# ScalarE writes each state of an LSTM and an RNN to its place, and the RNN's input projection is spread over 14 steps

**Trace summary.** One profiled execution on the slowest core, in us unless ns is written; L12 is line 12 of the kernel. 1 busy time (PEld: TensorE's weight loads), 2 busy tenths in 40 slices (PEclk: granted clock), 3 DMA queues, 4 the chain that ended last, 5 costly groups with the idle time before them and its releaser, 6 DMA issues. The chain is left out here.

```text
span 5221.5 us, 133011 instructions
## 1 busy us (share of the span) xinstructions
PE 4100.2 (79%) x52578; PEld 2623.7 (50%) x52578; DVE 2328.6 (45%) x7144; ACT 1531.7 (29%) x4871; POOL 1137.2 (22%) x1718
## 2 busy tenths in 40 slices
PE   6556488888888477888588888888887777498988
PEld 4433277777777333363244444444445665154544
DVE  4488433333333356621565556555653222333333
ACT  1112233333333233311333333333332232222222
POOL 0012500000000022100133333333332233222222
PEclk9789655555555599969799999999997555699999
DMA  3010000000000200000100000000000000000000
GB/s 97 0 47 25 17 4 4 3 3 4 4 3 4 62 22 14 17 23 0 37 1 1 1 1 1 1 1 1 1 1 5 0 0 22 30 4 8 4 8 8
DMA packets 75782, 63.87 MB, mean 12 GB/s; under 512 B 47194, under 2 KB 68131, under 8 KB 74728
## 3 DMA queue, kind: packets, MB, share of 16 engines
q1 hardware_dynamic: 75368, 57.60, 3.7%
HBM read 52.15 MB, written 5.44 MB: 11 GB/s over the span
## 5 line engine op out<-in xcount | busy, mean ns | idle before, releaser
L632 PE MATMUL banks<-hp,whp 128*128 128x8 f16 x24576 | 740.0, 168 | 192.4 <-DVE hp L689 146.6
L632 PEld LDWEIGHTS banks<-hp,whp 128*128 128x128 f16 x24576 | 696.0, 104 | 273.5 <-DVE hp L689 224.7
L875 DVE CUSTOM_DVE_ANT_0 att_sp<-att_sp,att_mask 128x132 f32<-128x132 f32 (+4 forms) x660 | 271.7, 458 | 363.8 <-PE att_sp L776 361.8
L762 PE MATMUL att_proj<-att_hT,att_w 128*128 128x512 f16 x1608 | 373.3, 381 | 55.5 <-POOL att_hT L1013 43.9
L808 PE MATMUL att_acc<-att_PT,att_V 128*128 128x512 f32 (+4 forms) x1300 | 386.7, 419 | 11.5 <-POOL att_PT L1004 11.5
L1447 PE MATMUL rnn_banks<-rnn_hp,rnn_whp 128*128 128x8 f16 x6144 | 277.7, 171 | 106.7 <-ACT rnn_hp L1459 105.9
L995 POOL TENSOR_TENSOR att_ab<-att_ab 128x512 f32<-128x512 f32 x134 | 170.0, 1269 | 671.7 <-DVE att_ab L858 671.7
L1447 PEld LDWEIGHTS rnn_banks<-rnn_hp,rnn_whp 128*128 128x128 f16 x6144 | 238.8, 107 | 140.9 <-ACT rnn_hp L1459 138.3
L684 DVE SCALAR_TENSOR_TENSOR carry<-ig 128x16 f32<-128x16 f32 x512 | 93.4, 182 | 469.8 <-ACT ig L655 469.8
L655 ACT ACTIVATE ig<-banks 128x32 f32<-128x32 f32 x512 | 101.2, 198 | 649.4 <-PE banks L632 649.4
L762 PEld LDWEIGHTS att_proj<-att_hT,att_w 128*128 128x128 f16 x1608 | 145.8, 97 | 244.2 <-issue 75.8
(11 more groups left out here) (447 smaller groups left out, 7298.6 us busy)
## 6 DMA issues: line engine op xcount, KB each, us to landing
edge_cb<-cols_scratch SPq DMA_DIRECT2D x16, 512.0 KB, 3.6
gen_w<-in_L_cond_W_dram SPq DMA_DIRECT2D x2, 3072.0 KB
mod_xn<-in_x_dram SPq DMA_DIRECT2D x8, 512.0 KB
XT<-in_xT_dram SPq DMA_DIRECT2D x1, 4096.0 KB
out_dram<-exp_ob SPq DMA_DIRECT2D x8, 512.0 KB, 2.9
attw_st<-in_L_attn_w_qkvT_dram SPq DMA_DIRECT2D x6, 512.0 KB
sel_wst<-in_L_ffn_Wq_dram SPq DMA_DIRECT2D x40, 64.0 KB
sel_wst<-in_L_ffn_Wk_dram SPq DMA_DIRECT2D x40, 64.0 KB
```

What stands on the lines that cost most here:

```text
L632: last=nc.tensor.matmul(out, whp[:,wpart,k,col:col+128], hp[:,k,hpart], start=False,stop=True,skip_group_check=True)
L762: last=nc.tensor.matmul(pj[:,b_,:],c_.w_of(n)[:,wpart,k,col:col+P],h_of(n)[:,xpart,k,PM:PM+T],start=(i==0),stop=(i==5)); i+=1
L875: i=nc.vector.tensor_tensor_reduce(out=s_ps[:,h,c0:c1],in0=s_ps[:,h,c0:c1],in1=c_.mask[:,mo+c0:mo+c1],scale=1.0,scalar=-3e38,op0=ALU.add,o ...
```

**Timings so far.**

| | before |
|---|---|
| time, median of 3 | 5221.66 us (5216.38 to 5229.85) |
| the profiled execution, time and span | 5223.37 us, 5221.5 us |
| TensorE, VectorE, ScalarE, GpSimd busy | 79%, 45%, 29%, 22% |
| 800 to 1000 us (LSTM): granted TensorE clock, GpSimd busy | 0.50, 18.58 us |
| 4100 to 4200 us (RNN): granted TensorE clock, GpSimd busy | 0.50, 28.59 us |
| idle of ScalarE ahead of the LSTM's first activation of a step (x512) | 649.4 us |

**Computes.**

```python
# x: (8, 512, 256); two of the blocks hold a recurrence over the 512 positions
x = x + L0_attn(L0_cond(x, cond), ...)
x = x + L0_ffn(lstm(x, cond, Wx, Wh, b), ...)      # the LSTM stage
x = x + L1_attn(L1_cond(x, cond, ...), ...)
x = x + L1_ffn(rnn(x, cond, Wx, Wh, b), ...)       # the RNN stage, then a mixture of experts

def lstm_step(h, c, xw_t):                         # xw = x @ Wx + b
    a = xw_t + h @ Wh                              # (8, 1024)
    i, f, o = sigmoid(a[:, :256]), sigmoid(a[:, 256:512]), sigmoid(a[:, 512:768])
    g = tanh(a[:, 768:])
    c = f * c + i * g
    h = o * tanh(c)
    return h, c

def rnn_step(h, xw_t):
    return tanh(xw_t + h @ Wh)                     # (8, 256)
```

**Patch.** In both stages `hist` and the GpSimd copies out of it go. In the LSTM VectorE writes the fp32 state to a tile of two steps, and ScalarE copies it to its position in HT. In the RNN ScalarE's second tanh writes straight to HT, from where VectorE reads it for the low part; the projection has its bias in one matmul (both parts on a padded 128-row operand), and its 28 matmuls go two at a time into 14 steps, with x staged a half earlier.

```diff
--- before.py
+++ after.py
@@ -564,7 +564,7 @@
         xs=sb("xs",[P,2,2,2,C,NB],F16)
         wxp=sb("wxp",[P,2,2,1024],F16); whp=sb("whp",[P,2,2,1024],F16); bp=sb("bp",[P,1024],F16); bhi=sb("bhi",[1,1024],F16)
         hp=sb("hp",[P,2,2,NB],F16)
-        hist=sb("hist",[P,2,2*C,NB])
+        h32=sb("h32",[P,2,2,NB])
         ig=sb("ig",[P,2,2*NB])
         keep=sb("keep",[P,2*NB,2])
         carry=sb("carry",[P,2*2*NB+2])
@@ -576,7 +576,6 @@
         ig_ready=sem("ig_ready"); f_ready=sem("f_ready"); o_ready=sem("o_ready")
         ig_tanh=sem("ig_tanh"); f_sig=sem("f_sig")
         gain_ready=sem("gain_ready"); cell_ready=sem("cell_ready"); tanh_ready=sem("tanh_ready"); h_ready=sem("h_ready")
-        hist_saved=sem("hist_saved")
         init=sem("init")
         NIT=T//(2*C); HALF=C//2
         block=ctx.enter_context(nc.Block())
@@ -591,7 +590,6 @@
             nc.gpsimd.memset(bp[:,:],0.0).then_inc(init,1)
             nc.gpsimd.memset(zeros[:,:,:],0.0).then_inc(zeroed,1)
             pool.wait_ge(zeroed,1)
-            pool.sem_inc(hist_saved,4)
             def stage(buf,first,before):
                 for k in range(2):
                     nc.gpsimd.tensor_copy(xf[:,k], XT[:,k,:,bass.ds(first,C)].rearrange("p b s -> p s b")).then_inc(x_fp32,1)
@@ -605,9 +603,6 @@
                 for st in range(2):
                     pool.wait_ge(x_projected, it*2+st+1)
                     stage(st, (it*2*C+2*C+st*C)%T, it*4+4+2*st)
-                    pool.wait_ge(h_ready, it*2*C+C*(st+1))
-                    for u in range(2):
-                        nc.gpsimd.tensor_copy(HT[:,u,:,bass.ds(it*2*C+st*C,C)].rearrange("p b t -> p t b"), hist[:,u,st*C:(st+1)*C,:]).then_inc(hist_saved,1)
         @block.tensor
         def _(pe):
             def project(st,half,bank,n):
@@ -659,6 +654,8 @@
                     nc.scalar.activation(og[:,:,:], gate_bank(st,2)[:,:,cs], ACT.Sigmoid)
                     act.wait_ge(cell_ready, it*2*C+s+1)
                     nc.scalar.activation(tc[:,:,:].rearrange("p u b -> p (u b)"), cell, ACT.Tanh, scale=0.5).then_inc(tanh_ready,1)
+                    act.wait_ge(split, it*2*C+s+1)
+                    nc.scalar.activation(HT[:,:,:,bass.ds(it*2*C+s,1)].rearrange("p u b a -> p u (b a)"), h32[:,:,s%2], ACT.Copy)
         @block.vector
         def _(dve):
 
@@ -687,11 +684,9 @@
                     nc.vector.tensor_tensor_scan(out=carry[:,0:2*2*NB],data0=keep[:,:,:].rearrange("p e two -> p (e two)"),data1=carry[:,1:2*2*NB+1],initial=0.0,op0=ALU.mult,op1=ALU.add).then_inc(cell_ready,1)
                     dve.wait_ge(tanh_ready, it*2*C+s+1)
                     nc.vector.tensor_tensor(hp[:,:,0],og[:,:,:],tc[:,:,:],ALU.mult).then_inc(hi_ready,1)
-                    if s%C==0:
-                        dve.wait_ge(hist_saved, it*4+2*(s//C)+2)
-                    nc.vector.tensor_tensor(hist[:,:,s],og[:,:,:],tc[:,:,:],ALU.mult).then_inc(split,1)
+                    nc.vector.tensor_tensor(h32[:,:,s%2],og[:,:,:],tc[:,:,:],ALU.mult).then_inc(split,1)
                     dve.wait_ge(split,it*2*C+s+1)
-                    nc.vector.tensor_tensor(hp[:,:,1],hist[:,:,s],hp[:,:,0],ALU.subtract).then_inc(h_ready,1)
+                    nc.vector.tensor_tensor(hp[:,:,1],h32[:,:,s%2],hp[:,:,0],ALU.subtract).then_inc(h_ready,1)
 
 
 def kv_tiles():
@@ -1386,11 +1381,11 @@
         wx=sb("wx",[P,2,D]); wh=sb("wh",[P,2,D]); b=sb("b",[1,D])
         xs=sb("xs",[P,2,2,2,2,C//2,NB],F16)
         xf=sb("xf",[P,2,2,C//2,NB]); zeros=sb("zeros",[P,C//2,NB])
-        wxp=sb("wxp",[P,2,2,D],F16); whp=sb("whp",[P,2,2,D],F16); bp=sb("bp",[1,2,D],F16)
-        hp=sb("hp",[P,2,2,NB],F16); hist=sb("hist",[P,2,2*C,NB]); ones=sb("ones",[1,W],F16)
+        wxp=sb("wxp",[P,2,2,D],F16); whp=sb("whp",[P,2,2,D],F16); bp=sb("bp",[P,D],F16); bhi=sb("bhi",[1,D],F16)
+        hp=sb("hp",[P,2,2,NB],F16); ones=sb("ones",[P,W],F16)
         loaded=sem("loaded"); init=sem("init"); zeroed=sem("zeroed"); wsplit=sem("wsplit"); h0split=sem("h0split")
         x_fp32=sem("x_fp32"); x_hi=sem("x_hi"); x_staged=sem("x_staged"); x_projected=sem("x_projected")
-        pre_ready=sem("pre_ready"); hi_ready=sem("hi_ready"); h_fp32=sem("h_fp32"); h_ready=sem("h_ready"); hist_saved=sem("hist_saved")
+        pre_ready=sem("pre_ready"); hi_ready=sem("hi_ready"); h_fp32=sem("h_fp32"); h_ready=sem("h_ready")
         def pre(st,par): return banks[:,st,par,0:2*W].rearrange("p (u s b) -> p u s b",u=2,b=NB)
         block=ctx.enter_context(nc.Block())
         @block.sync
@@ -1401,9 +1396,9 @@
         @block.gpsimd
         def _(pool):
             nc.gpsimd.memset(ones[:,:],1.0).then_inc(init,1)
+            nc.gpsimd.memset(bp[:,:],0.0).then_inc(init,1)
             nc.gpsimd.memset(zeros[:,:,:],0.0).then_inc(zeroed,1)
             pool.wait_ge(zeroed,1)
-            pool.sem_inc(hist_saved,4)
             def stage(st,half,before=0):
                 n=0
                 for par in range(2):
@@ -1416,26 +1411,22 @@
                         pool.wait_ge(x_hi, before+n)
                         nc.gpsimd.tensor_tensor(xs[:,st,1,k,par], xf[:,k,par], xs[:,st,0,k,par], ALU.subtract).then_inc(x_staged,1)
             stage(0,0)
+            stage(1,C//2,4)
             with pool.Fori(0,NIT) as it:
                 for st in range(2):
                     pool.wait_ge(x_projected, it*2+st+1)
-                    stage(1-st, it*C+C//2 if st==0 else (it*C+C)%(T//2), it*8+4*(st+1))
-                    pool.wait_ge(h_ready, it*2*C+C*(st+1))
-                    for u in range(2):
-                        nc.gpsimd.tensor_copy(HT[:,u,:,bass.ds(it*2*C+st*C,C)].rearrange("p b t -> p t b"), hist[:,u,st*C:(st+1)*C,:]).then_inc(hist_saved,1)
+                    stage(st, (it*C+C+st*(C//2))%(T//2), it*8+8+4*st)
         @block.tensor
         def _(pe):
-            def project(st,par,tiles=(0,1)):
-                for u in tiles:
-                    for part in range(2):
-                        nc.tensor.matmul(pre(st,par)[:,u], bp[0:1,part,u*P:u*P+P], ones[0:1,:], start=(u==0 and part==0),stop=False,skip_group_check=True)
-                    for k in range(2):
-                        for wpart,xpart in ((0,0),(1,0),(0,1)):
-                            last=nc.tensor.matmul(pre(st,par)[:,u], wxp[:,wpart,k,u*P:u*P+P], xs[:,st,xpart,k,par], start=False,stop=False,skip_group_check=True)
-                return last
-            pe.wait_ge(init,1); pe.wait_ge(wsplit,6); pe.wait_ge(h0split,4); pe.wait_ge(x_staged,4)
-            project(0,0)
-            project(0,1).then_inc(x_projected,1)
+            def project(st,n):
+                par,u,c=n//14,n//7%2,n%7
+                out=pre(st,par)[:,u]
+                if c==0: return nc.tensor.matmul(out, bp[:,u*P:u*P+P], ones[:,:], start=(u==0),stop=False,skip_group_check=True)
+                k,(wpart,xpart)=(c-1)//3,((0,0),(1,0),(0,1))[(c-1)%3]
+                return nc.tensor.matmul(out, wxp[:,wpart,k,u*P:u*P+P], xs[:,st,xpart,k,par], start=False,stop=False,skip_group_check=True)
+            pe.wait_ge(init,2); pe.wait_ge(wsplit,7); pe.wait_ge(h0split,4); pe.wait_ge(x_staged,4)
+            for n in range(28): last=project(0,n)
+            last.then_inc(x_projected,1)
             with pe.Fori(0,NIT) as it:
                 for s in range(2*C):
                     st,cs=divmod(s,C); par=cs%2; j=cs//2
@@ -1446,10 +1437,10 @@
                                 for wpart in wparts:
                                     last=nc.tensor.matmul(pre(st,par)[:,u,j], whp[:,wpart,k,u*P:u*P+P], hp[:,k,hpart], start=False,stop=True,skip_group_check=True)
                     last.then_inc(pre_ready,1)
-                    if cs>=8 and cs%2==0:
-                        if cs==8: pe.wait_ge(x_staged, it*8+4*(st+2))
-                        last=project(1-st,(cs-8)//4,((cs//2)%2,))
-                        if cs==14: last.then_inc(x_projected,1)
+                    if cs<14:
+                        if cs==0: pe.wait_ge(x_staged, it*8+8+4*st)
+                        for n in range(2*cs,2*cs+2): last=project(1-st,n)
+                        if cs==13: last.then_inc(x_projected,1)
         @block.scalar
         def _(act):
             with act.Fori(0,NIT) as it:
@@ -1457,16 +1448,20 @@
                     st,cs=divmod(s,C); par=cs%2; j=cs//2
                     act.wait_ge(pre_ready, it*2*C+s+1)
                     nc.scalar.activation(hp[:,:,0], pre(st,par)[:,:,j], ACT.Tanh).then_inc(hi_ready,1)
-                    if cs==0: act.wait_ge(hist_saved, it*4+2*st+2)
-                    nc.scalar.activation(hist[:,:,s], pre(st,par)[:,:,j], ACT.Tanh).then_inc(h_fp32,1)
+                    nc.scalar.activation(HT[:,:,:,bass.ds(it*2*C+s,1)].rearrange("p u b a -> p u (b a)"), pre(st,par)[:,:,j], ACT.Tanh).then_inc(h_fp32,1)
         @block.vector
         def _(dve):
             dve.wait_ge(loaded,48)
-            for n,(src,dst) in enumerate(((wx[:,:,:],wxp),(wh[:,:,:],whp),(b[0:1,:],bp))):
```

(8 more changed lines are left out.)

**Outcome.** The edit cost 0.96% of the run time.

The changed kernel took 5270.49 us (median of four runs, 5265.93 to 5284.10), the kernel before, run four times beside it, 5221.69 us: a ratio of 1.0096, with an interval of 1.0080 to 1.0113. It is 48.8 us slower, far outside the noise.

A forecast was written before the change was run, and what follows sets the result against it. The chains of steps in the LSTM and RNN bound the kernel. RNN: about 16 us gained against added register addresses, net +4 to +43 us; LSTM 0 to -8 us. Expected 5240 us, range 5208 to 5268.

The forecast's parts named there:

- the low half of the RNN's state comes later: RNN: ScalarE's second tanh and VectorE's subtract address HT through a moving register, both between high and low half: 0.115 us a step.
- The step that failed: RNN, price of the moving addresses: 59 us in 512 steps, 44 if 0.03 us is to spare, VectorE's share alone 20 to 35.
- 0.03 us that the low half was thought to have to spare: RNN plain step: eight of twelve weight loads end near 5.08, the low half is there at about 5.05; at most 0.03 us spare.
- The shares: RNN: a moving address costs 46 ns in ScalarE's queue and 69 ns in VectorE's, 0.115 us a step together.
- The projection's gain: RNN: eight projection matmuls leave 128 of 512 steps, two fit into TensorE's gap of 0.28 us; gain about 16 us.
- The LSTM held: LSTM: ScalarE's extra copy falls into idle and is free; x staging starts earlier and meets other VectorE work: 0 to -8 us.

**Why the prediction missed the size.**

The prediction was "slower", 5240 us with a range of 5208 to 5268; 5270.49 us came out, above the range.

- **Main cause: the low half of the RNN's state comes later in each of 512 steps, and this was foreseen.** The low half is the fp32 state minus its fp16 high half; TensorE needs it for the last four of a step's twelve products, and the change makes VectorE read the fp32 state back from its moving place in HT. With ScalarE writing the state to a small tile of fixed address too, VectorE reading that tile, and all else as changed, the kernel took 5199.27 us instead of 5270.49, and the loop of the 512 steps 427.1 instead of 496.9 us. The detour over HT costs 69.8 us. Three parts of it were measured by taking them out one after the other: VectorE's moving address 44.8 us, then ScalarE's moving address 11.0 us, then the place with elements 2 KB apart 14.0 us. Less the 15.5 us that the new projection gains, this is the loop's 54.3 us of loss.
- **The step that failed is the price of this detour.** The prediction charged the two moving addresses with the lengths of register operations seen in other stages, 59 us in all, took off 15 us for 0.03 us that the low half was thought to have to spare, or ScalarE's whole part, or both, and came to 20 to 59 us; the place it left out, without a reason. The detour measured 69.8 us. The middle of 20 to 59 lies 30 us below that, which is about the distance from 5240 to 5270.49.
- **There was nothing to spare.** The prediction set the low half against the end of the eighth weight load. But the loads overlap: one lasts 104 ns, and eight of them took 0.29 us, so they begin about 0.03 us apart, and the ninth could have begun near 4204.99 (an estimate from these figures). In a plain step of the kernel before it began at 4205.06, 0.05 us after the low half was made, and so it did in 383 of 511 steps (in the other 128 the projection had held TensorE back). In the changed kernel it began 0.05 us after the low half too. The low half was the later one from the start, so the 0.13 us that VectorE lost are the 0.13 us by which the step grew.
- **The shares were wrong, and their sum was near by luck.** The two addresses together measured 55.8 us, close to the 59 that 46 ns for ScalarE and 69 for VectorE give, but the step lost 21 and 88 ns. VectorE's register operation lasted only 46 ns here (the 69 ns came from an instruction that moves two of its operands). It begins 37 ns after ScalarE's write has ended, and the subtract begins 47 ns after it (medians of 512 steps): 0.13 us from the write to the subtract, where it is 0.03 us with a fixed address. ScalarE's register operation lasted 37 ns and runs while the first tanh is still in work, so its length does not show; the second tanh began 0.09 us after the first instead of 0.08 with a fixed address, and took 198 ns instead of 192. The Trainium skill, page "Perfetto Trace Analysis", section "Per-engine timelines", says that an instruction of VectorE waits for its semaphore in a queue behind the sequencer, which goes on to the next, while an instruction of the sequencer alone holds the sequencer during its wait. The trace agrees: the register operation starts only after the write that is waited for, and the gap from that write to the subtract grew by 0.10 us, over twice the operation's 46 ns.
- **The projection's gain was right in size and wrong in reason.** 16 us were forecast from taking eight matmuls out of four of 16 steps and putting two into each of 14 (the loop's 442.6 us less 425 for plain steps, from which it came, are 17.6). With the low half from the small tile the loop is 15.5 us shorter than before (427.1 against 442.6). But with the matmuls bunched again, seven in each of four steps, the same kernel took 5200.76 us and its loop 427.4 us. Spreading gained nothing. A step with seven took 0.82 us, one with the eight of the kernel before 0.95. The gain lies in what is projected at once: seven matmuls with one full bias operand, where there were eight with two one-row operands, fit into TensorE's wait. Whether the one-row form or the eighth matmul made the difference stays open.
- **The LSTM held.** Its loop went from 1131.7 to 1129.8 us, and to 1125.6 to 1128.0 in the five kernels of the experiments, where 0 to -8 us were forecast. ScalarE's copy (0.23 us) lies between 1201.27 and 1201.50, and ScalarE's next work comes at 1201.96. A moving address shows no cost there: no one waits for that write.

**What to carry to other kernels.**

In a chain of short steps, let the value that the next step waits for go through a small tile with a fixed address, and write its copy to the moving place with an instruction that no one waits for: here that turned 48.8 us of loss into 19 us of gain (5199.27 against 5218.42 for the kernel before, run beside it). Price a moving address on the chain by what the step loses, not by the length of the register operation, and price the place apart from the address. Before you grant a value time to spare, look at when the instruction that needs it begins: if it begins at a constant time after the value, there is none. Work put into gaps needs no spreading if it already fits: look at where its first load begins against the last load before it.

**What was not expected of the hardware.**

- A register operation of 46 ns between a wait and a VectorE instruction lengthened the step by 88 ns; one of 37 ns behind a running ScalarE instruction by 21 ns.
- Writing 16 fp32 elements per partition with 2 KB between them took ScalarE 192 ns instead of 178, and the loop grew by 27 ns a step. The Trainium skill, page "SBUF — State Buffer", section "Door 1: The DMA port swizzle", says that accesses pay for each crossing to another line of 16 bytes; the runs agree in direction, and do not show the mechanism.
- Weight loads of a one-row bias operand began 0.02 us after the loads ahead of them had ended, while those of a 128-row operand began 0.08 us before that end.
